# A condition-mixed LoRA layer: the last tiles' residual handed to GpSimd, and a bias product moved up

## The chip, the cores and the metric

The kernel runs on one core of one Trainium2 chip. The metric is the device time of one execution in microseconds. A median of several runs is given with the lowest and highest of them. One execution was also taken by the hardware profiler; its trace is what the rows below come from.

## What is computed

For x of 128 samples, 32 channels and 512 columns, and a condition of 128 by 128:

```python
h   = gelu(cond @ W0 + b0)
h   = gelu(h @ W1 + b1)
att = softmax(h @ W2 + b2)                       # 128 x 8
agg_w = einsum('bk,koi->boi', att, weight)       # a 32 x 32 matrix per sample
agg_b = att @ bias_k
y   = einsum('boi,bih->boh', agg_w, x) + agg_b[:, :, None]
res = y @ W_base.T + b_base                      # 512 -> 512
ax, probs = y @ A_w.T, softmax(y @ router_w.T)   # rank 16, 8 experts
mixed = sum_e probs[e] * (ax @ cores[e])
out = x + res + 2 * mixed @ B_w.T
```

Everything is float32 at the borders. The large products are made of three passes over high and low parts (float32r), so a product of high by high, high by low and low by high stands for one float32 product.

## The kernel before, in words

The rows of x, 4096 of them with 512 columns, are 32 tiles of 128 rows (four samples of 32 channels). A tile t and a half h (256 output columns each) go through these stages. `product(t, h)` multiplies the transposed x with the transposed W_base (half 0 also carries the 24 columns of A_w and the router), twelve passes into a PSUM bank. ScalarE copies that to `u_h` and VectorE subtracts it to get `u_l`. `mix_first` and `mix_second` multiply by the block matrix of the four samples, three passes. `tail(t)` adds the rank-16 part and the biases to both halves. VectorE then adds x and writes `out_sb`, and SP stores 256 KB per tile.

Every engine works through an order that is written out by hand; the engines meet at semaphores only. The work is done in pairs of tiles. The expert part of a pair runs on VectorE (`small_columns`, `routed`), ScalarE (`exps`, `high_zT`, `high_mT`), VectorE again (`low_zT`, `low_mT`), and `tail` of the pair waits for `low_mT`.

The front, up to about 10 us, computes the condition's attention and prepares the weights. TensorE's order is: a few warming products, the transposed condition, W0's product (into `pz`), filler transposes of the identity (`keep_busy`, their numbers are in `WARM`), W1's product, one filler, the transposes of W_base's first chunk, of A_w and the router, of the second chunk, of x's tile 0, then the logits (h2 by W2, and b2 by a one-row product of ones), the transposes of the mixing kernels and of x's tile 1, and `product(0, 0)`. ScalarE's order there is h1's and h2's Gelu, the table of Exp, `arT`'s copy, `high_w(1)`, `high_x(0)`, the Exp of the logits. VectorE's is `low_w(0)`, the low part of A_w and router, `low_w(1)`, `low_x(0)` in two halves (`xT_l`), the maximum of the logits (`cnmax`).

The end, tiles 26 to 31, is halved: `halves` lists the halves that VectorE adds x to by itself, in its order; `added` lists those that ScalarE copies from PSUM (`copy_half`) and to which GpSimd adds x in place. For the second halves of tiles 30 and 31, TensorE adds x itself, by a product of the identity with x in `mix_second`, and ScalarE only copies (`final_second`). SP's last store of tile 30 waits for that copy. The first half of tile 31 is stored by SP, the second by ScalarE's queue.

Of the kernel before, what the change touches and what calls it, by code (L numbers as in the profile page):

```python
# [7 lines left out]
ALU = mybir.AluOpType  # L8
ACT = mybir.ActivationFunctionType
AX_X = mybir.AxisListType.X  # L10

P = 128

WARM = {"first": 2, "start": 4, "condT": 3, "h1": 4, "h2": 1}


def adaln_ffn(nc, x, cond, W0, b0, W1, b1, W2, b2, weight, bias_k, W_base, b_base, A_w, B_w,
              router_w, cores, out):
    BATCH, CH, D = x.shape
    KC = W2.shape[1]  # L20
# [5 lines left out]
    LAST = TILES - 1  # L26
# [23 lines left out]
    LATE = TILES - 2  # L50
# [8 lines left out]
    with ExitStack() as ctx:  # L59
# [14 lines left out]
        ones_row = sb("ones_row", [1, P])  # L74

        cond_sb = sb("cond_sb", [P, P])
        condT = sb("condT", [P, P])
        W0_sb = sb("W0_sb", [P, P])
        W1_sb = sb("W1_sb", [P, P])
        W2_sb = sb("W2_sb", [P, KC])  # L80
        b0_col = sb("b0_col", [P, 1])
        b1_col = sb("b1_col", [P, 1])
        b2_row = sb("b2_row", [1, KC])
        h1T = sb("h1T", [P, P])
        h2T = sb("h2T", [P, P])
        cnmax = sb("cnmax", [P, 1])
# [72 lines left out]

        w_banks = [banks[:, b] for b in (0, 1, 2, 1)]  # L160
        arT = banks[:, R1, 0:DC * SM]
        kwrep_ps = banks[:, R1, 0:KO]
        attcol_ps = banks[:, R1, 0:TILES * KC]
        bwT = banks[0:2 * R, 3]
# [27 lines left out]


        halves = ((26, 0), (27, 0), (26, 1), (27, 1), (28, 1), (29, 0), (30, 0), (31, 0))
        added = ((28, 0), (29, 1))
        HALVED = halves[0][0]

        def half_no(t, h):
# [64 lines left out]
        @block.sync  # L263
        def _(sp):
            def load_wb(c):
                sp.dma_start(Wb_sb[:, c, :], W_base[c * P:(c + 1) * P, :]).then_inc(ld_wb[c], 16)

            def load_x(t):
                sp.dma_start(x_sb[:, t % XBUFS, :], x_t[t]).then_inc(ld_x[t % XBUFS], 16)

            def load_r(j):
                t, slot = 2 * j + EARLY, 2 * j % RBUFS * SPT
                wait_past(sp, xT_ok, 2 * j + 2 - RBUFS)
                for q in range(DC):
                    sp.dma_start(x_re[q * CH:(q + 1) * CH, slot:slot + 2 * SPT],
                                 x_q[q][:, t * SPT:(t + 2) * SPT]).then_inc(ld_r[j % (RBUFS // 2)], 16)

            sp.dma_start(cond_sb[:], cond).then_inc(ld_cond, 16)
            sp.dma_start(W0_sb[:], W0).then_inc(ld_w0, 16)
            sp.dma_start(W1_sb[:], W1).then_inc(ld_w1, 16)  # L280
            sp.dma_start(ar_sb[0:R, :], A_w).then_inc(ld_ar, 16)
            sp.dma_start(ar_sb[R:SM, :], router_w).then_inc(ld_ar, 16)
            load_wb(0)
            load_wb(1)
            load_x(0)
            load_x(1)
            load_wb(2)
            load_wb(3)
            for j in range(RBUFS // 2):
                load_r(j)  # L290

            sp.wait_ge(aggb_hl_ok, 2)
            for r, part in enumerate((0, 1, 0)):
                sp.dma_start(bias_rows[BIAS + r:BIAS + r + 1, :],
                             aggb_hl[:, part, :].bitcast(F32)).then_inc(rows_back, 16)
            sp.wait_ge(zeros_set, 1)
            sp.wait_ge(bb_l_ok, 1)
            sp.dma_start(tail_w[BIAS + 3:BIAS + NBIAS, :].bitcast(F32),
                         bb_hl[:].rearrange("p r o -> p (r o)").bitcast(F32)).then_inc(tail_rows, 16)
            for t in range(2, 4):  # L300
                load_x(t)
            sp.wait_ge(wsum_h_ok, 1)
            sp.wait_ge(wsum_l_ok, 1)
            for r, part in enumerate((0, 0, 1)):
                sp.dma_start(tail_w[BIAS + r:BIAS + r + 1, :].bitcast(F32),
                             wsum_hl[:, part, :].bitcast(F32)).then_inc(tail_rows, 16)
            for t in range(4, XBUFS):
                load_x(t)
            load_r(4)
            load_r(5)  # L310

            for t in range(TILES):
                if t < HALVED:
                    sp.wait_ge(final_ok, t + 1)
                elif t < LATE - 2:
                    sp.wait_ge(final_half_ok, max(half_no(t, 0), half_no(t, 1)))
                elif t < LATE:
                    sp.wait_ge(final_half_ok, half_no(t, 1 if t == 28 else 0))
                    sp.wait_ge(final_added_ok, t - LATE + 3)
                else:  # L320
                    sp.wait_ge(final_half_ok, half_no(t, 0))
                if t == LAST:
                    sp.dma_start(out_t[t][:, 0:OH], out_sb[:, t % OBUFS, 0:OH]).then_inc(stored[t % OBUFS], 16)
                else:
                    if t == LATE:
                        sp.wait_ge(final_act_ok, 1)
                    sp.dma_start(out_t[t], out_sb[:, t % OBUFS, :]).then_inc(stored[t % OBUFS], 16)
                if t + XBUFS < TILES:
                    load_x(t + XBUFS)
                if t % 2 == 0 and t // 2 + 6 < (TILES - EARLY) // 2:  # L330
                    load_r(t // 2 + 6)
            for j in range(OBUFS):
                sp.wait_ge(stored[j], 16 * (TILES // OBUFS + (1 if j == LAST % OBUFS else 0)))
# [146 lines left out]
        def _(pe):  # L480
# [54 lines left out]
            def mix_second(t):  # L535
                if t == 0:
                    pe.wait_ge(attcol_ok, 1)
                if t <= HALVED:
                    wait_past(pe, final_ok, t)
                elif t == 28:  # L540
                    pe.wait_ge(final_half_ok, half_no(26, 1))
                elif t == 30:
                    pe.wait_ge(final_half_ok, half_no(28, 1))
                else:
                    pe.wait_ge(u_l_ok, {27: u_no(30, 0), 29: u_no(30, 1), 31: u_no(31, 1)}[t])
                mix(t, 1, r1_bank(t))
                if t >= LATE:
                    pe.wait_ge(ld_x[t % XBUFS], 16 * (t // XBUFS + 1))
                    pe.matmul(banks[:, r1_bank(t), 0:OH], ident[:], x_sb[:, t % XBUFS, OH:O],  # L549
                              start=False, stop=False, skip_group_check=True)  # L550
# [30 lines left out]
            def keep_busy(n):  # L581

                for _ in range(n):
                    pe.transpose(banks[:, U0, 0:P], ident[:], ident[:])  # L584

            def transposes_w(c):
                pe.wait_ge(ld_wb[c], 16)
                for k in range(DC):
                    last = pe.transpose(w_banks[c][:, k * P:(k + 1) * P],  # L589
                                        Wb_sb[:, c].rearrange("p (d k) -> p k d", k=DC)[:, k, :], ident[:])  # L590
                last.then_inc(wT_ps, 1)
# [17 lines left out]
            pe.wait_ge(condT_ok, 1)  # L609
            pe.matmul(pz[:, P:2 * P], W0_sb[:], condT[:], start=True, stop=True).then_inc(h1_ps, 1)  # L610
            keep_busy(WARM["h1"])
            pe.wait_ge(ld_w1, 16)
            pe.wait_ge(h1_ok, 1)
            pe.matmul(pz[:, 0:P], W1_sb[:], h1T[:], start=True, stop=True).then_inc(h2_ps, 1)
# [7 lines left out]
            transposes_w(1)  # L622
            transposes_x(0)
            pe.wait_ge(ld_w2, 16)
            pe.wait_ge(ld_b2, 16)
            pe.wait_ge(ones_set, 1)
            pe.wait_ge(h2_ok, 1)
            pe.wait_ge(wsum_a_ok, 1)
            pe.matmul(pz[:, P:P + KC], h2T[:], W2_sb[:], start=True, stop=False)
            pe.matmul(pz[:, P:P + KC], ones_row[:], b2_row[:], start=False, stop=True)  # L630
            pe.matmul(wsum_bc, wsum_a[:].to_broadcast([SM, P]), ident[0:SM, 0:SM],
                      start=True, stop=True).then_inc(clog_ps, 1)
            pe.wait_ge(kw4_ok, 1)
# [3 lines left out]
            last.then_inc(kwrep_ps_ok, 1)  # L637
            transposes_x(1)
            product(0, 0)
            transposes_w(2)  # L640
            pe.wait_ge(sel_ok, 1)
            pe.wait_ge(kwrep_ok, 1)
# [73 lines left out]
        def _(act):  # L716
# [53 lines left out]
                               ACT.Copy).then_inc(half_copied, 1)  # L770

            def final_second(t):
                act.wait_ge(tail_ps, t + 2 if t == LAST else t + 1)
                act.wait_ge(stored[t % OBUFS], 16 * (t // OBUFS))
                act.activation(out_sb[:, t % OBUFS, OH:O], banks[:, r1_bank(t), 0:OH],
                               ACT.Copy).then_inc(final_act_ok, 1)
# [17 lines left out]
            high_w(1)  # L794
            high_x(0)
            act.wait_ge(cnmax_ok, 1)
            act.activation(cexp[:], pz[:, P:P + KC], ACT.Exp, bias=cnmax[:, 0:1],
                           accum_out=csum[:, 0:1]).then_inc(cexp_ok, 1)
            high_x(1)
            high_u(0, 0)  # L800
# [61 lines left out]
            copy_half(28, 0)  # L862
            high_mT(15)
            copy_half(29, 1)
            final_second(LATE)
            final_second(LAST)
            act.wait_ge(final_act_ok, 2)
            act.dma_start(out_t[LAST][:, OH:O], out_sb[:, LAST % OBUFS, OH:O]).then_inc(stored[LAST % OBUFS], 16)

        @block.vector  # L870
        def _(dve):
# [110 lines left out]
            low_w(1)  # L982
            low_x(0)
            dve.wait_ge(clog_ps, 1)
            dve.tensor_reduce(cnmax[:], pz[:, P:P + KC], AX_X, ALU.max, negate=True).then_inc(cnmax_ok, 1)
            dve.wait_ge(kwrep_ps_ok, 1)
            dve.tensor_copy(kwrep[:].rearrange("p k o -> p (k o)"), kwrep_ps).then_inc(kwrep_ok, 1)
            dve.wait_ge(cexp_ok, 1)
# [108 lines left out]
```

## Time and profile before

| | us |
|---|---|
| median of 3 runs | 154.01 (153.72 to 154.39) |
| the profiled execution | 153.74 |
| its span, first to last instruction | 151.9 |
| TensorE busy in the span | 147.5 |
| VectorE / GpSimd / ScalarE busy | 132.2 / 118.5 / 77.8 |

The span lies inside the device time; 1.84 us of the profiled execution are outside it. Times in the trace are from the span's start. TensorE's matmuls are pipelined and their ends are modelled, so a start, and the start of a weight load, says more than a duration; engine names are PE (matmul), PEld (weight load), DVE (VectorE), ACT (ScalarE), POOL (GpSimd), SP (SyncE), and a name with a q is that engine's queue of issues.

### The profile page before, as it was taken

The page shows a single profiled execution, that of the slowest core. Times are in us where ns is not written, and L with a number is a line of the kernel's source. Part 1 is how long each engine was busy: PE and PEld are TensorE (multiplying, and loading weights), DVE is VectorE, ACT ScalarE, POOL GpSimd, SP SyncE. Part 2 cuts the span into 40 slices and gives each one's busy share as a digit, 9 for nine tenths or more (in the row PEclk, how much of TensorE's full clock was granted, in tenths as well). Part 3 has the DMA queues.
Part 4 walks back from the last instruction along what each step waited for, and adds up shares of the span by engine and source line. Part 5 has one row for each costly group of instructions (what it writes and reads, how often), then busy time and mean ns, then how long its engine had stood idle before and what let it go on. Part 6 is the DMA issues. An engine that isn't in the chain of part 4 may idle for free.

```text
span 151.9 us, 3635 instructions
## 1 busy us (share of the span) xinstructions
PE 147.5 (97%) x1161; PEld 144.9 (95%) x1161; DVE 132.2 (87%) x274; ACT 77.8 (51%) x237; POOL 118.5 (78%) x164
## 2 busy tenths in 40 slices
PE   7999999999999999999999999999999999999992
PEld 6899999899999999999999999999999999999981
DVE  4389979999999997999999999999999999877872
ACT  2567677554546272644446462726444464624441
POOL 7864787989898989898787879797887878796030
PEclk9999999999999999999999999999999999999999
DMA  3999943189999996858393927666343525030306
GB/s 73 272 280 185 192 77 141 52 262 199 240 268 235 304 236 222 214 172 243 108 274 110 254 91 227 192 203 217 138 138 107 173 73 188 19 139 4 138 30 246
DMA packets 27552, 26.34 MB, mean 173 GB/s; under 512 B 2756, under 2 KB 18884, under 8 KB 27534
## 3 DMA queue, kind: packets, MB, share of 16 engines
q1 hardware_dynamic: 26764, 25.87, 63.1%
q8 instruction: 9, 0.15, 0.5%
q0 software_dynamic: 192, 0.11, 0.4%
q10 hardware_dynamic: 578, 0.14, 0.4%
q14 instruction: 9, 0.07, 0.2%
HBM read 17.67 MB, written 8.39 MB: 171 GB/s over the span
## 4 chain that ended last, share of the span: by engine, by line
PE 92%; DVE 4%; issue 1%; ACT 1%; DVEq 0%; ACTq 0%
PE banks L507 59%; PE banks L518 15%; PE banks L575 5%; PE pz L556 2%; PE banks L584 2%; PE pz L564 2%; DVE z L917 2%; PE banks L589 1%; PE pz L565 1%; PE banks L602 1%; DVE u_l L873 1%; PE banks L596 1%; PE banks L549 1%; DVE tail_w L1029 0%; PE pz L610 0%
## 5 line engine op out<-in xcount | busy, mean ns | idle before, releaser
L507 PE MATMUL banks<-WT_h,xT_h 128*128 128x280 f32 (+1 forms) x256 | 75.1, 293 | 0.2 <-DVE u_l L873 0.2
L507 PE MATMUL banks<-WT_l,xT_h 128*128 128x280 f32 (+1 forms) x256 | 73.2, 286 | 0.0
L507 PE MATMUL banks<-WT_h,xT_l 128*128 128x280 f32 (+1 forms) x256 | 73.1, 286 | 0.0
L730 ACT ACTIVATE u_h<-banks 128x280 fp32r<-128x280 f32 (+1 forms) x64 | 25.2, 393 | 47.0 <-PE banks L507 46.7
L507 PEld LDWEIGHTS banks<-WT_h,xT_h 128*128 128x128 f32 x256 | 48.1, 188 | 0.5 <-DVE u_l L873 0.3
L507 PEld LDWEIGHTS banks<-WT_l,xT_h 128*128 128x128 f32 x256 | 48.2, 188 | 0.0
L507 PEld LDWEIGHTS banks<-WT_h,xT_l 128*128 128x128 f32 x256 | 48.1, 188 | 0.0
L339 POOL TENSOR_TENSOR xT_l<-xT,xT_h 128x512 fp32r<-128x512 f32 x29 | 37.7, 1299 | 2.6 <-ACT xT_h L724 0.4
L882 DVE STREAM_TRANSPOSE xT<-x_re 128x512 f32<-128x512 f32 x30 | 33.2, 1106 | 0.3 <-issue 0.3
L873 DVE TENSOR_TENSOR u_l<-banks,u_h 128x280 fp32r<-128x280 f32 (+1 forms) x64 | 27.5, 430 | 5.8 <-ACT u_h L730 5.2
L917 DVE SCALAR_TENSOR_TENSOR z<-small,rinv,eprob 128x128 f32<-128x128 f32 x32 | 25.1, 824 | 1.6
L345 POOL TENSOR_TENSOR term<-kwrep,attcol 128x512 f32<-128x512 f32 x16 | 16.8, 1051 | 4.0 <-ACT attcol L803 2.8
L724 ACT ACTIVATE xT_h<-xT 128x512 fp32r<-128x512 f32 x30 | 18.7, 625 | 1.6 <-DVE xT L882 1.6
L379 POOL TENSOR_TENSOR A_l<-ablk,A_h 128x256 fp32r<-128x256 f32 x16 | 11.9, 745 | 9.4 <-ACT A_h L735 9.0
L518 PE MATMUL banks<-u_h,A_h 128*128 128x280 f32 (+1 forms) x64 | 18.4, 288 | 0.0
L518 PE MATMUL banks<-u_h,A_l 128*128 128x280 f32 (+1 forms) x64 | 18.3, 286 | 0.0
L518 PE MATMUL banks<-u_l,A_h 128*128 128x280 f32 (+1 forms) x64 | 18.2, 285 | 0.0
L935 DVE TENSOR_TENSOR out_sb<-banks,x_sb 128x512 f32<-128x512 f32 x26 | 17.6, 677 | 0.0
L741 ACT ACTIVATE eprob<-small,nmax 128x8 f32<-128x8 f32 x32 | 9.4, 295 | 9.5 <-DVE nmax L909 9.5
L575 PE MATMUL banks<-tail_w,tail_s 128*128 128x256 f32 x64 | 13.1, 286 | 0.0
L349 POOL TENSOR_TENSOR term<-term 128x256 f32<-128x256 f32 x16 | 11.8, 739 | 1.3
L518 PEld LDWEIGHTS banks<-u_h,A_h 128*128 128x128 f32 x64 | 12.1, 189 | 0.0
(131 smaller groups left out, 204.5 us busy)
## 6 DMA issues: line engine op xcount, KB each, us to landing
x_sb<-in_x_dram SPq DMA_DIRECT2D x32, 256.0 KB, 3.5
out_dram<-out_sb SPq DMA_DIRECT2D x31, 256.0 KB, 2.3
x_re<-in_x_dram SPq DMA_DIRECT2D x60, 128.0 KB, 5.2
Wb_sb<-in_L_ffn_W_base_dram SPq DMA_DIRECT2D x4, 256.0 KB, 4.1
W_sb<-in_L_cond_W_dram SPq DMA_DIRECT2D x2, 64.0 KB, 2.5
out_dram<-out_sb ACTq DMA_DIRECT2D x1, 128.0 KB, 1.9
out_dram<-out_sb SPq DMA_DIRECT2D x1, 128.0 KB, 2.0
cond_sb<-in_cond_dram SPq DMA_DIRECT2D x1, 64.0 KB, 2.2
```

The costliest lines, as they stand in the source:

```text
L339: pool.tensor_tensor(xT_l[:, t % TBUFS], xT[:, t % 2], xT_h[:, t % TBUFS].bitcast(F32), ALU.subtract).then_inc(xT_lp_ok, 1)
L345: pool.tensor_tensor(term[:], kwrep[:].unsqueeze(1).to_broadcast([P, 2, KC, CH]), attcol[:, 2 * p:2 * p + 2, :].unsqueeze(3).to_broadcast( ...
L379: pool.tensor_tensor(A_l[:, p % ABUFS].rearrange("p n t -> p (n t)"), ablk[:].rearrange("p n s o -> p (n s o)"), A_h[:, p % ABUFS].rearran ...
L507: last = pe.matmul(u_ps_of(t, h), a[:, t % TBUFS, c, :], w[:, c, h, 0:COLS[h]], start=(c == 0 and n == 0), stop=(c == DC - 1 and n == 2))
L518: last = pe.matmul(banks[:, bank, 0:COLS[h]], left[:, a, n, :], right[:, t % UBUFS, h, 0:COLS[h]], start=(m == 0), stop=(m == 2))
L575: last = pe.matmul(banks[:, bank, 0:OH], tail_s[:, t // 2 % 2, t % 2, :], tail_w[:, h * OH:(h + 1) * OH], start=False, stop=True, skip_gro ...
L724: act.activation(xT_h[:, t % TBUFS], xT_ps_of(t) if t < EARLY else xT[:, t % 2], ACT.Copy).then_inc(xT_h_ok, 1)
L730: act.activation(u_h[:, t % UBUFS, h, 0:COLS[h]], u_ps_of(t, h), ACT.Copy).then_inc(u_h_ok, 1)
L873: return dve.tensor_tensor(out_, whole, high.bitcast(F32), ALU.subtract)
L882: dve.transpose(xT[:, t % 2].rearrange("p c (s i) -> p c s i", s=SPT), x_re[:, slot:slot + SPT].rearrange("p s (d c) -> p c s d", c=DC)).t ...
L917: dve.scalar_tensor_tensor(out=z[:, n], in0=small[:, n, 0:R].unsqueeze(1).to_broadcast([P, E, R]), scalar=rinv[:, n:n + 1], in1=eprob[:, n ...
L935: dve.tensor_tensor(out_sb[:, t % OBUFS, :].rearrange("p (h o) -> p h o", h=2), banks[:, t % 4:r1_bank(t) + 1:r1_bank(t) - t % 4, 0:OH], x ...
```

## The change

Three things. The second half of tile 30 leaves TensorE's x product: ScalarE copies it as `copy_half(30, 1)`, and GpSimd adds x as the third of `added`; SP's store of tile 30 now waits for GpSimd. The second half of tile 31 stays as it was. The b2 product of the logits moves up, between W0's and W1's product, in place of one of the four fillers there; the logits get columns of bank 2 of their own (`clog`) for that, which stay open until W2's product. Because the third chunk of W_base is transposed into bank 2, `transposes_w(2)` now waits until the Exp has read the logits.

```diff
-WARM = {"first": 2, "start": 4, "condT": 3, "h1": 4, "h2": 1}
+WARM = {"first": 2, "start": 4, "condT": 3, "h1": 3, "h2": 1}
...
+        clog = banks[:, 2, 0:KC]
...
-        added = ((28, 0), (29, 1))
+        added = ((28, 0), (29, 1), (30, 1))
...
                     if t == LATE:
-                        sp.wait_ge(final_act_ok, 1)
+                        sp.wait_ge(final_added_ok, 3)
...
-                if t >= LATE:
+                if t == LAST:
                     pe.wait_ge(ld_x[t % XBUFS], 16 * (t // XBUFS + 1))
                     pe.matmul(banks[:, r1_bank(t), 0:OH], ident[:], x_sb[:, t % XBUFS, OH:O],
                               start=False, stop=False, skip_group_check=True)
...
             keep_busy(WARM["h1"])
+            pe.wait_ge(ld_b2, 16)
+            pe.wait_ge(ones_set, 1)
+            pe.matmul(clog, ones_row[:], b2_row[:], start=True, stop=False, skip_group_check=True)
             pe.wait_ge(ld_w1, 16)
...
             pe.wait_ge(ld_w2, 16)
-            pe.wait_ge(ld_b2, 16)
-            pe.wait_ge(ones_set, 1)
             pe.wait_ge(h2_ok, 1)
             pe.wait_ge(wsum_a_ok, 1)
-            pe.matmul(pz[:, P:P + KC], h2T[:], W2_sb[:], start=True, stop=False)
-            pe.matmul(pz[:, P:P + KC], ones_row[:], b2_row[:], start=False, stop=True)
+            pe.matmul(clog, h2T[:], W2_sb[:], start=False, stop=True, skip_group_check=True)
...
             product(0, 0)
+            pe.wait_ge(cexp_ok, 1)
             transposes_w(2)
...
-            final_second(LATE)
+            copy_half(30, 1)
             final_second(LAST)
-            act.wait_ge(final_act_ok, 2)
+            act.wait_ge(final_act_ok, 1)
...
```

The Exp and the maximum read `clog` instead of `pz`.

## Rows read from the trace of the kernel before

**Rows 1.** The page: busy time, granted clock in 40 slices, DMA issues.

```profile
PE 147.5 (97%) x1161; PEld 144.9 (95%) x1161; DVE 132.2 (87%) x274; ACT 77.8 (51%) x237; POOL 118.5 (78%) x164
...
PEclk9999999999999999999999999999999999999999
...
W_sb<-in_L_cond_W_dram SPq DMA_DIRECT2D x2, 64.0 KB, 2.5
```

**Rows 2.** Chain of waits, 0 to 30 us: start, us, what (count).

```profile
4.75 0.85 PE banks L584 x4
5.60 0.53 PE pz L614 x2
...
6.34 0.55 PE banks L589 x4
...
8.76 0.31 PE pz L630 x2
...
11.78 0.47 PE banks L589 x4
```

**Rows 3.** Timeline of the front: start, us, engine, line, what, idle before.

```profile
2.16 0.54 ACTq L781 DMA_DIRECT2D b_row<-in_L_cond_b_dram  x1
4.85 0.37 ACT L786 ACTIVATE h1T<-pz,b_col 128x128 f32<-128x128 f32 x1 [0.62 <-PE pz L610]
5.33 0.50 PEld L614 LDWEIGHTS pz<-h1T,W_sb 128*128 128x128 f32 x2
8.19 0.60 ACT L757 ACTIVATE WT_h<-banks 128x512 fp32r<-128x512 f32 x1
8.82 0.69 DVE L873 TENSOR_TENSOR WT_l<-banks,WT_h 128x512 fp32r<-128x512 f32 x1 [0.29 <-ACT WT_h L757]
9.43 0.41 DVE L873 TENSOR_TENSOR xT_l<-banks,xT_h 128x256 fp32r<-128x256 f32 x1
9.96 0.19 PEld L507 LDWEIGHTS banks<-WT_h,xT_h 128*128 128x128 f32 x1
10.28 0.27 ACT L797 ACTIVATE cexp<-pz,cnmax 128x8 f32<-128x8 f32 x1 [1.00 <-DVE cnmax L985]
```

**Rows 4.** Chain of waits, 130 to 152 us.

```profile
147.03 0.43 PE banks L549 x2
```

**Rows 5.** Timeline of the tail.

```profile
146.48 0.38 ACT L751 ACTIVATE tail_s<-pz 96x256 fp32r<-96x256 f32 x1 [0.43 <-PE pz L565]
146.89 0.42 DVE L873 TENSOR_TENSOR tail_s<-pz,tail_s 16x256 fp32r<-16x256 f32 x1 [0.31 <-ACT tail_s L751]
147.21 0.73 POOL L476 TENSOR_TENSOR out_sb<-out_sb,x_sb 128x256 f32<-128x256 f32 x1 [0.28 <-ACT out_sb L769]
147.42 0.30 PEld L575 LDWEIGHTS banks<-tail_w,tail_s 128*128 128x128 f32 x2 [0.36 <-issue]
147.97 0.38 ACT L775 ACTIVATE out_sb<-banks 128x256 f32<-128x256 f32 x1 [0.84 <-PE banks L575]
148.97 0.42 DVE L945 TENSOR_TENSOR out_sb<-banks,x_sb 128x256 f32<-128x256 f32 x1 [0.47 <-PE banks L575]
149.40 0.40 ACTq L868 DMA_DIRECT2D out_dram<-out_sb  x1
```

**Rows 6.** Timeline of SP's queue in the tail.

```profile
148.01 0.84 SPq L327 DMA_DIRECT2D out_dram<-out_sb  x2
149.42 0.33 SPq L323 DMA_DIRECT2D out_dram<-out_sb  x1
```

**Rows 7.** Stretches of 0.2 us; last two columns: DMA share and GB/s.

```profile
148.80:149.00 0.20, 0.15 (x2) 0.00 (x0) 0.03 (x1) 0.01 (x1) 0.00 (x0) 1.00 0.69 276
...
150.00:150.20 0.20, 0.00 (x0) 0.00 (x0) 0.00 (x0) 0.00 (x0) 0.00 (x0) 1.00 0.74 277
150.20:150.40 0.20, 0.00 (x0) 0.00 (x0) 0.00 (x0) 0.00 (x0) 0.00 (x0) 1.00 0.50 174
...
151.00:151.20 0.20, 0.00 (x0) 0.00 (x0) 0.00 (x0) 0.00 (x0) 0.00 (x0) 1.00 0.10 26
```

More of the change, by code:

```diff
@@ L772, in final_second @@
             def final_second(t):
-                act.wait_ge(tail_ps, t + 2 if t == LAST else t + 1)
+                act.wait_ge(tail_ps, t + 2)
                 act.wait_ge(stored[t % OBUFS], 16 * (t // OBUFS))
@@ L796, in _ @@
             act.wait_ge(cnmax_ok, 1)
-            act.activation(cexp[:], pz[:, P:P + KC], ACT.Exp, bias=cnmax[:, 0:1],
+            act.activation(cexp[:], clog, ACT.Exp, bias=cnmax[:, 0:1],
                            accum_out=csum[:, 0:1]).then_inc(cexp_ok, 1)
@@ L984, in _ @@
             dve.wait_ge(clog_ps, 1)
-            dve.tensor_reduce(cnmax[:], pz[:, P:P + KC], AX_X, ALU.max, negate=True).then_inc(cnmax_ok, 1)
+            dve.tensor_reduce(cnmax[:], clog, AX_X, ALU.max, negate=True).then_inc(cnmax_ok, 1)
             dve.wait_ge(kwrep_ps_ok, 1)
```

## The prediction, on record before the changed kernel ran

> **What bounds the kernel now.** I read the page first. TensorE is busy in 147.5 of 151.9 us, so whatever moves its last instruction moves the end, and whatever only frees another engine does not [rows 1]. The chain of waits comes next, for the two stretches that the change touches. In the front it runs on TensorE without a break from 1 us to 22 us [rows 2], which looks as if any product taken out there were saved. The timeline corrects that. The weight load for the first product of tile 0 starts at 9.96 us, and VectorE's first half of `xT_l` ends at 9.43 + 0.41 = 9.84 us [rows 3]. The same gap of 0.11 us stands between VectorE's `low_mT(15)` (146.89 + 0.42 = 147.31) and the weight load that waits for it (147.42) [rows 5], so the lag of such a release is 0.11 us and `product(0, 0)` is released by VectorE, not by the transposes ahead of it. VectorE's order before it is `low_w(1)` at 8.82, which waited 0.29 us for ScalarE, whose `high_w(1)` at 8.19 stands behind the Exp table, `h2T` and so W1's product [rows 3]. So one thing in the front counts: when W1's product is done.
>
> In the tail the reader is to look at the weight load of `tail(30)` at 147.42, idle for 0.36 us before it [rows 5]: TensorE had loaded the identity for x and had nothing released. After that TensorE runs densely to its last product, and VectorE's last add ends at 148.97 + 0.42 = 149.39 [rows 5]. Everything later is store: the issues at 149.40 and 149.42, bytes until about 151.02, and then the end of the span at 151.9 [rows 5 to 7].
>
> **Front, part 1: b2's product leaves the logits.** The chain has it at 0.31 us, two passes [rows 2]. Without it, TensorE reaches `product(0, 0)` up to 0.31 us sooner, but VectorE does not: 9.95 stays the earliest release. What it saves is put at nothing. If that cover were gone it would be worth up to 0.31 us.
>
> **Front, part 2: one filler less, b2's product ahead of W1's.** A filler transpose takes 0.85 / 4 = 0.21 us here, against 0.47 / 4 = 0.12 us for the transposes at 11.78 [rows 2]. The granted clock of the page reads 9 tenths or more in every slice [rows 1], yet the spacing is nearly double: this stretch runs at the 1.2 GHz level, the later one at 2.4 GHz. The four transposes from 6.34 us take 0.55, or 0.14 each [rows 2]: the step falls in them. No row shows a pair of eight-column passes at 1.2 GHz. The nearest row is b2's own pair at the 2.4 GHz level, 0.31 us in the chain, weights and lag included; I take that, for there is next to nothing to stream. From above: 0.53 us, W1's own pair at the slow level with all 128 columns [rows 2]. From below: 0.21, no dearer than the filler that it replaces. So W1's product is delayed by 0.31 - 0.21 = 0.10 us, between 0 and 0.32. It cannot be a gain: W1's weight load at 5.33 starts 0.11 us after `h1T` ended (4.85 + 0.37 = 5.22), so it already starts as soon as h1 lets it [rows 3]. The delay goes one for one through `h2T`, the table, `high_w(1)`, `low_w(1)` and `xT_l` to `product(0, 0)`; from there TensorE is dense and it reaches the end. Queued behind it on TensorE are the transposes of W and x, which have no slack against ScalarE either.
>
> The Trainium skill (TensorE: Matmul & The Clock Gate, LDWEIGHTS) states that a weight load is paid by its columns at 1.2 columns per ns, whatever the rows in use. An estimate by it is two loads of 107 ns and two streams of eight columns, some 0.23 us, and the delay would be 0.02 us instead of the value taken. No row of the slow stretch tests it.
>
> **Front, part 3: the waits.** The wait for b2 moves to 5.2 us. Its load was issued from ScalarE's queue at 2.16 for 0.54 us [rows 3]; with the 2.5 us to landing of the small loads around it it is there at about 4.7 [rows 1]. The issue itself isn't moved. The new wait of `transposes_w(2)` for `cexp_ok` stands at 11.6 us; the Exp starts at 10.28 and takes 0.27 [rows 3], so it costs nothing, with about a microsecond of cover. If it bit, `product(1, 0)` and the attention columns would queue behind it. The new place of the logits in bank 2 costs nothing, the same operations read it.
>
> **Tail, part 1: x's product of tile 30.** Two passes go. They are not on the path: `tail(30)` waits for `low_mT(15)`, whose source is ScalarE's `tail_s` copy at 146.48 [rows 5]. Without them the load starts at 147.31 + 0.06 to 0.11, so 0 to 0.05 us are won; I take 0.05. The idle time grows from 0.36 us to about 0.7. If the `tail_s` chain had been early, the pair would be worth its 0.43 us in the chain [rows 4]; that is the other end.
>
> **Tail, part 2: x added by GpSimd.** `copy_half(30, 1)` does what `final_second(30)` did, at 147.97 for 0.38 us [rows 5]. Less the 0.05 it ends at 148.30. GpSimd starts about 0.10 later and takes 0.73 [rows 5]: 149.13. Nothing is queued ahead of it (its previous add ended at 147.94) and nothing behind. SP issues the store 0.07 later, at 149.20 (previous case: add done 147.94, issue 148.01) [rows 5, 6]. Before, it issued it at 148.52, the second of the two issues that end at 148.85 [rows 6]. So tile 30's store is 0.68 us later, and behind it on SP's queue stands the first half of tile 31, issued at 149.42 before [rows 6] and now about 0.4 us after 149.20, at 149.6. ScalarE's own issue at 149.40 moves by the 0.05 alone.
>
> What the later store is worth is a matter of bytes. Bytes of a store begin about 0.86 us after its issue: 148.01 to the slice at 148.8; 149.40 to the slice at 150.2, half full. Tiles 29 and 30 went through back to back, from about 148.86 to 150.15, so two tiles take 1.29 us; then there was a lull, and tile 31 (half of that, in two stores) ended near 151.02 [rows 7]. Now tile 30's bytes begin at 149.20 + 0.86 = 150.06 and tile 31's follow without a lull: 150.06 + 1.29 = 151.35, that is 0.33 us later than 151.02. The other ends: a store that hides altogether (-0.05, what TensorE won), and one whose whole 0.68 us is passed on.
>
> **Sum.** Front 0 + 0.10, tail +0.33 (the 0.05 is in it): +0.43 us. The profiled execution took 153.74 us, 1.84 of it outside the span, and is 0.27 us under the median 154.01. It would become 154.17, and the median 154.4, or +0.3%. This is a forecast of no change: about 0.5% (0.77 us) is what a measurement of this kernel can tell from none.
>
> **Rivals.** *A: the late store is hidden and b2 costs no more than its filler.* For it: lulls in the stores. Against it: the lull is only some 0.15 us (0.26 and 0.50 of two slices of 0.2 us) [rows 7]. It gives 154.0 to 154.1.
>
> *B: the removed products are worth what the chain shows.* 0.31 at the front and up to 0.43 at the tail against 0.38 for the store (the full 0.33 + 0.05): 154.01 - 0.36 = 153.65. Against it: both stand before a release by VectorE that they don't move.
>
> *C: slower, by the clock.* The step from 1.2 to 2.4 GHz falls near 6.5 us now [rows 2]. TensorE had then run transposes and a few products with hardly a gap. One full transpose becomes two passes with eight columns. If the step came only after `transposes_x(0)`, twelve transposes at 0.12 us each would take 1.4 us more, of which the 0.31 taken out ahead of `product(0, 0)` covers a part: it would begin 1.1 us later. With the tail's 0.33 this is 154.01 + 1.43 = 155.4. It decides from about 1.5 us of slip on (0.75 us more on TensorE, 0.31 of it covered). Nothing in the rows says that the step is near an edge; nothing excludes it.
>
> *D: the clock steps up earlier.* If it did so by W1's product, W1's pair takes 0.27 instead of 0.53, everything behind it gains 0.26, and the result is 154.1; a gain in all only with more than the chain offers. The Trainium skill (TensorE: Matmul & The Clock Gate, Part 4) says that transposes don't count as activity as products do, which would favour D over C, for a product replaces a transpose. The trace disagrees in part: the step comes between transposes.
>
> *E: slower, by the stores.* Tile 30's store and tile 31's halves get in each other's way, 0.68 instead of 0.33, and b2 costs 0.32: 155.0.
>
> **Chances.** Forecast 0.55, A 0.17, B 0.09, C 0.07, D 0.05, E 0.07. The forecast's own range is 154.2 to 154.7. With A, B, D and E and a spread of the medians of some 0.3 us, the range is 153.6 to 155.0; it leaves out C and the ends. Faster by over 0.5%: 0.06, from B and what I haven't seen. Slower by over 0.5%: 0.13, C and most of E. Within: 0.81.
>
> **What the profile after would show.** W1's weight load near 5.4, `h2T` and the Exp table 0.1 later, `product(0, 0)` near 10.06 though the transposes before it end near 9.75; `tail(30)` at the same distance from `low_mT(15)` with 0.7 us idle; GpSimd's third add from 148.4 to 149.2, SP's last two issues 0.4 us apart and the second after ScalarE's own; bytes without a lull until 151.4. It is wrong if `product(0, 0)` begins before 9.9, if transposes stay 0.21 us apart after 6.9, or if the last byte still comes 1.6 us after VectorE's last add (149.39 to 151.02).

## The result and the profile after

| | before | after |
|---|---|---|
| median of 6 executions, us | 153.88 (153.72 to 154.39) | 156.35 (154.34 to 157.25) |
| ratio | | 1.0079 (95% interval 1.0052 to 1.0107) |
| the profiled execution, us | 153.74 | 154.34 |
| its span, us | 151.9 | 152.5 |

The change makes the kernel slower. Two numbers say it, and they answer different questions: the ratio compares only executions within 1.5% of the fastest of their kernel, and of the changed kernel three of six lie outside that. The six are 154.34, 155.48, 155.51, 157.19, 157.22 and 157.25 us, with mean granted clocks of 1.000, 0.998, 0.998 and three times 0.995. The profile is of the shortest. So it shows 0.6 us of loss and can't show the 1 to 3 us more that the others have; those took a profile of a long execution.

First the shortest execution. Its front, in the timeline (start, us, engine, line, what, idle time before), answers to [rows 3]:

```profile
4.79 0.37 ACT L788 ACTIVATE h1T<-pz,b_col 128x128 f32<-128x128 f32 x1 [0.56 <-PE pz L611]
5.25 0.47 PEld L615 LDWEIGHTS banks<-b_row,ones_row 1*128 1x128 f32 x2 [0.33 <-issue]
5.74 0.30 PEld L618 LDWEIGHTS pz<-h1T,W_sb 128*128 128x128 f32 x2
6.31 0.56 PEld L590 LDWEIGHTS banks<-ident,Wb_sb 128*128 128x128 f32 x4 [0.20 <-DMA Wb_sb<-in_L_ffn_W_base_dram]
6.33 0.37 ACT L791 ACTIVATE h2T<-pz,b_col 128x128 f32<-128x128 f32 x1 [1.18 <-PE pz L618]
7.58 0.75 PE L590 MATMUL banks<-ident,Wb_sb 128*128 128x128 f32 x4
8.36 0.60 ACT L759 ACTIVATE WT_h<-banks 128x512 fp32r<-128x512 f32 x1
8.99 0.69 DVE L875 TENSOR_TENSOR WT_l<-banks,WT_h 128x512 fp32r<-128x512 f32 x1 [0.31 <-ACT WT_h L759]
9.60 0.41 DVE L875 TENSOR_TENSOR xT_l<-banks,xT_h 128x256 fp32r<-128x256 f32 x1
10.13 0.19 PEld L508 LDWEIGHTS banks<-WT_h,xT_h 128*128 128x128 f32 x1 [0.21 <-issue]
```

W1's weights are loaded at 5.74 instead of 5.33 us, and b2's load stands behind 0.33 us of idle time. `product(0, 0)` begins at 10.13 instead of 9.96, again 0.11 to 0.12 us after VectorE's half of `xT_l` (9.60 + 0.41), and now TensorE idles 0.21 us for it: what was taken out of the logits came back as idle time.

Not all of the 0.17 us is b2's. Two rows of the kernel before stand against the ones above:

```profile
6.23 0.37 ACT L789 ACTIVATE h2T<-pz,b_col 128x128 f32<-128x128 f32 x1 [1.01 <-PE pz L614]
7.41 0.75 PE L589 MATMUL banks<-ident,Wb_sb 128*128 128x128 f32 x4
```

`h2T` is 0.10 us late (6.33 against 6.23), although W1's load is 0.41 late: its pair is loaded at the faster level (0.30 us against 0.50). ScalarE's `high_w(1)` starts 0.03 us after TensorE's second four transposes of W_base end, in both profiles (7.41 + 0.75 and 8.19; 7.58 + 0.75 and 8.36). These are 0.17 late, and ahead of the first four TensorE idled 0.20 us for W_base's first chunk, which had not landed. The change doesn't touch that load. In the four profiled executions with the old front (the kernel before, the tail alone, and the two last kernels of the table below) `product(0, 0)`'s load begins at 9.96, 9.72, 10.04 and 10.38 us. So one profile's 0.17 can't be put down to the change.

The tail, again the timeline, then stretches of 0.2 us with DMA share and GB/s in the last columns; they answer to [rows 5 to 7]:

```profile
147.04 0.42 DVE L875 TENSOR_TENSOR tail_s<-pz,tail_s 16x256 fp32r<-16x256 f32 x1 [0.31 <-ACT tail_s L753]
147.58 0.30 PEld L576 LDWEIGHTS banks<-tail_w,tail_s 128*128 128x128 f32 x2 [0.59 <-issue]
148.12 0.38 ACT L771 ACTIVATE out_sb<-banks 128x256 f32<-128x256 f32 x1 [0.83 <-PE banks L576]
148.58 0.73 POOL L477 TENSOR_TENSOR out_sb<-out_sb,x_sb 128x256 f32<-128x256 f32 x1 [0.49 <-ACT out_sb L771]
149.12 0.42 DVE L947 TENSOR_TENSOR out_sb<-banks,x_sb 128x256 f32<-128x256 f32 x1 [0.48 <-PE banks L576]
149.55 0.38 ACTq L870 DMA_DIRECT2D out_dram<-out_sb  x1
149.77 0.42 SPq L324 DMA_DIRECT2D out_dram<-out_sb  x1
```

```profile
150.00:150.20 0.20, 0.00 (x0) 0.00 (x0) 0.00 (x0) 0.00 (x0) 0.00 (x0) 1.00 0.00 0
150.20:150.40 0.20, 0.00 (x0) 0.00 (x0) 0.00 (x0) 0.00 (x0) 0.00 (x0) 1.00 0.85 328
...
151.40:151.60 0.20, 0.00 (x0) 0.00 (x0) 0.00 (x0) 0.00 (x0) 0.00 (x0) 1.00 0.98 343
151.60:151.80 0.20, 0.00 (x0) 0.00 (x0) 0.00 (x0) 0.00 (x0) 0.00 (x0) 1.00 0.14 41
```

`tail(30)` still starts 0.12 us after `low_mT(15)` (147.04 + 0.42). The idle time ahead of it grew from 0.36 to 0.59 us, and nothing was won: VectorE's last add is at 149.12, 0.15 later than before, what the front left. GpSimd's add ends at 149.31, and tiles 30 and 31 go out without a lull from 150.2 to 151.63. The last byte comes 2.08 us after ScalarE's last issue (149.55 to 151.63); before it was 1.62 (149.40 to 151.02). So of the 0.6 us, 0.15 were there before the tail began and 0.46 come from the stores.

### The profile page after: what moved, and what is told of

The parts are those of the page before. It is cut to its first block, busy times and chain, and to the rows that moved or that the text cites. A ratio compares the mean times of both kernels' runs of the same rounds, so it can differ in the third digit from the quotient of the medians.

```text
span 152.5 us, 3632 instructions
## 1 busy us (share of the span) xinstructions
PE 147.2 (96%) x1158; PEld 144.2 (95%) x1158; DVE 132.1 (87%) x274; ACT 77.9 (51%) x237; POOL 119.2 (78%) x165
## 4 chain that ended last, share of the span: by engine, by line
PE 91%; DVE 4%; issue 2%; ACT 1%; DVEq 0%; ACTq 0%
PE banks L508 59%; PE banks L519 15%; PE banks L576 5%; PE pz L557 2%; PE pz L565 2%; DVE z L919 2%; PE banks L590 2%; PE banks L585 1%; PE pz L566 1%; PE banks L603 1%; DVE u_l L875 1%; PE banks L597 1%; DVE tail_w L1031 0%; PE pz L611 0%; PE banks L623 0%
```

## The experiments

Every kernel was run beside the kernel before, on the same chip. There were three groups, each on a chip of its own: from the tail alone to the kernel before with three fillers (beside 35 executions of the kernel before), from the changed kernel's second profile to b2 behind W1 (beside 23), and the rest (beside 34). "Long" below is an execution over 155 us whose mean granted clock is 0.993 or more. The kernel before had none among 98 executions; five of them were over 155, but with a granted clock of 0.976 to 0.989, a different disturbance that three executions of other kernels here share. They are not counted as long. Long ones near 155.6 us are within the ratio's 1.5% and so in it; the medians of the changed kernel and of the one with one filler are single executions.

| kernel | executions | long | median of those up to 155 us | ratio (95%) |
|---|---|---|---|---|
| changed | 7 | 6 | 154.34 | 1.0079 (1.0052 to 1.0107) |
| tail alone | 12 | 0 | 154.12 | 1.0017 (1.0001 to 1.0033) |
| front alone | 12 | 3 | 153.89 | 1.0007 (0.9984 to 1.0031) |
| changed, b2 loaded first | 12 | 6 | 154.13 | 1.0037 (1.0011 to 1.0062) |
| before, three fillers | 12 | 0 | 153.81 | 0.9991 (0.9976 to 1.0006) |
| changed, four fillers | 12 | 6 | 154.16 | 1.0054 (1.0024 to 1.0085) |
| before, one filler | 6 | 5 | 154.66 | 1.0142 (1.0095 to 1.0189) |
| changed, b2 behind W1 | 12 | 2 | 154.27 | 1.0044 (1.0020 to 1.0068) |
| changed, b2 back at the logits | 11 | 1 | 154.44 | 1.0034 (1.0013 to 1.0056) |
| changed, b2 first, four fillers | 12 | 2 | 154.25 | 1.0045 (1.0019 to 1.0071) |
| tail reordered | 12 | 0 | 153.94 | 0.9996 (0.9983 to 1.0009) |
| tail alone, tile 30 in halves | 12 | 0 | 154.10 | 1.0013 (0.9998 to 1.0028) |

**The two parts by themselves.** The tail alone is the diff of `added`, `mix_second`, `final_second` and SP's wait; the front alone is the rest.

> The tail's part of the change alone (GpSimd adds x to tile 30's second half), the front as before. If the changed kernel's 156.35 us median comes from the front: about 0.45 us over the kernel before, mean granted clock 1.000 in every execution, no execution over 155. If it comes from the tail (TensorE idle 0.59 us ahead of the load for tail(30)): some executions at 155.5 to 157 as in the changed kernel, with a mean granted clock of 0.995 to 0.998.

Measured: 154.11 us, 153.91 to 154.79, none long. The ratio, 1.0017, amounts to 0.26 us. Its last byte comes 2.08 us behind ScalarE's last issue (149.15 to 151.23), as in the changed kernel. The mean granted clock was below 1 in several executions, 0.993 the lowest, and this was not expected; in its profile the column falls to 0.50 only after TensorE's last product, while the stores run:

```profile
151.00:151.20 0.20, 0.00 (x0) 0.00 (x0) 0.00 (x0) 0.00 (x0) 0.00 (x0) 0.50 1.01 353
```

So a mean of 0.995 says nothing of lost product time by itself.

> The front's part alone (b2's product in place of a filler, logits in bank 2), the tail as before. If the front is the cause: executions of two or three levels, some near 153.9 to 154.1, some 1.2 to 3 us longer, those with a mean granted clock under 1. If the tail is the cause: within 0.2 us of the kernel before, clock 1.000.

Measured: nine executions between 153.63 and 154.99, one at 155.22, two at 157.68 and 157.75. The long ones are the front's. The other nine have a median of 153.89; that of the 35 of the kernel before beside them is 153.86. The three long ones had a granted clock of 1.000, which the expectation had wrong.

**A profile of a long execution.** The changed kernel, unchanged:

> The changed kernel once more, for its profile, which may be of one of its long executions. If a long execution is a late step from 1.2 to 2.4 GHz in the front: a span of 153.7 or 155.4 us, the transposes 0.21 us apart far beyond 6.5 us and product(0, 0) 1.2 to 3 us later than 10.16, everything behind 13 us as before. If it is a fall of the clock in mid kernel or in the tail: the front as in the first profile and a stretch of products with starts 0.23 us instead of 0.12 us apart later.

Measured: 157.29 us, a long one. Its chain of waits in the front (start, us, what, count):

```profile
4.73 0.64 PE banks L585 x3
5.37 0.52 PE banks L615 x2
5.89 0.72 PE pz L618 x2
6.62 0.21 PE banks L585
6.83 0.85 PE banks L590 x4
...
9.35 0.85 PE banks L597 x4
...
12.44 2.43 PE banks L508 x12
14.87 0.47 PE banks L590 x4
```

The same chain in the short execution, and below it the one of a second long execution (157.24 us, the changed kernel with four fillers):

```profile
9.62 0.48 PE banks L597 x4
10.11 0.05 issue
10.16 1.79 PE banks L508 x12
```

```profile
12.64 2.18 PE banks L508 x12
14.82 0.47 PE banks L590 x4
```

The reader is to look at durations of equal work. Four transposes take 0.85 us at 6.83 and still at 9.35, that is 0.21 each, the 1.2 GHz level; `product(0, 0)` takes 2.43 us of the chain instead of 1.79 and ends at 14.87 instead of 11.95. The timeline inside it gives the moment: starts are 0.23 us apart until 14.11 and 0.13 from 14.31 on. There the clock steps to 2.4 GHz, nearly 8 us later than in the profile of before. The loss is 14.87 - 11.95 = 2.92 us, and the spans differ by 3.0 (155.5 to 152.5). Next to nothing is lost anywhere else. The second long execution has the same shape: its transposes and its first products are at the slow level, and `product(0, 0)` ends at 14.82. What the long executions near 155.6 us look like inside, no profile shows. And the page's clock row does not show the late step:

```profile
PEclk9999999999999999999999999999999999999998
```

How far does the moment move when the front is left alone? Of the four profiles with the old front, the tail alone has the earliest step, near 4.1 us: its four fillers are loaded in 0.47 us instead of 0.87. The tail alone with tile 30 in halves has the latest, near 7.0: its first four transposes of W_base are slow, its second four fast.

```profile
4.19 0.47 PEld L584 LDWEIGHTS banks<-ident 128*128 128x128 f32 x4
```

```profile
6.37 0.94 PE banks L591 x4
...
7.90 0.68 PE banks L591 x4
```

The other two have it near 5 and 6.4. So the moment moves by 3 us from execution to execution, and the profiles of short executions of all kernels here have it between 4.1 and about 7.2. In the three long ones that were profiled it comes at 13.9 to 14.3. In these three the step is not a little later but by some 7 us.

**Why b2's product costs more than 0.31 us.** Two theories: TensorE waits for b2's load, or it is the product itself. The edit puts the load first on ScalarE's queue.

```diff
+            act.dma_start(b2_row[:], b2.unsqueeze(0)).then_inc(ld_b2, 16)
             act.dma_start(b0_col[:], b0.unsqueeze(1)).then_inc(ld_b0, 16)
...
-            act.dma_start(b2_row[:], b2.unsqueeze(0)).then_inc(ld_b2, 16)
```

> The changed kernel, with b2's load the first of ScalarE's four instead of the fourth, so that TensorE does not wait 0.33 us for it at 4.9 us. If that wait makes the clock step late: mean clock 1.000 in nearly every execution and about 154.3 us. If it is the filler's missing columns, or the tail: the same spread of levels as the changed kernel, up to 157 us, though the gap at 4.9 us is gone.

Measured: six long ones of twelve. The idle time did not go. Weight loads, with b2 loaded first:

```profile
5.15 0.29 PEld L615 LDWEIGHTS banks<-b_row,ones_row 1*128 1x128 f32 x2 [0.31 <-issue]
5.46 0.30 PEld L618 LDWEIGHTS pz<-h1T,W_sb 128*128 128x128 f32 x2
```

in the front alone:

```profile
5.08 0.29 PEld L615 LDWEIGHTS banks<-b_row,ones_row 1*128 1x128 f32 x2 [0.17 <-issue]
```

and in the long execution:

```profile
5.30 0.50 PEld L615 LDWEIGHTS banks<-b_row,ones_row 1*128 1x128 f32 x2 [0.33 <-issue]
5.82 0.50 PEld L618 LDWEIGHTS pz<-h1T,W_sb 128*128 128x128 f32 x2
```

An idle time stands ahead of the one-row weight load in each, 0.31 to 0.33 us or 0.17. With the load of b2 first in the queue, issued at 0.76 us instead of 2.16, it is still 0.31: the theory of the DMA wait falls. What sets its length is the filler ahead of it, not the level of the pair behind it. Here are the three fillers, first with b2 loaded first, then in the front alone:

```profile
4.18 0.66 PEld L585 LDWEIGHTS banks<-ident 128*128 128x128 f32 x3
```

```profile
4.29 0.62 PEld L585 LDWEIGHTS banks<-ident 128*128 128x128 f32 x3
```

In both the pair behind is at the faster level (0.29 us). With b2 loaded first all three fillers are slow and the idle time is 0.31; in the front alone the last one is already faster and it is 0.17. And in the long execution the same time stands ahead of another load of few rows behind full ones, the first of 24 rows:

```profile
7.61 0.55 PEld L623 LDWEIGHTS banks<-ident,ar_sb 24*128 24x128 f32 x4 [0.33 <-issue]
```

This fits time inside TensorE (a weight load of few rows that isn't taken ahead of the products before it, as the full ones are), but only the pattern shows this; no run isolates it. The pair itself then takes 0.49 to 0.52 us at the slow level. W1's weights are loaded at 5.82 in the long execution instead of 5.33, 0.49 us late, where the forecast had 0.10. In the front alone and with b2 loaded first, where the step comes before the pair, it is 5.39 and 5.46. The Trainium skill (TensorE: Matmul & The Clock Gate, LDWEIGHTS) prices such a pair by its columns, an estimate of 0.23 us; the traces have over twice that.

**Which part of the front makes the step late?** Three fillers without b2's product there:

> The kernel before with three fillers instead of four ahead of W1's product and nothing in the place of the fourth, so TensorE idles 0.1 to 0.2 us for h1 there. If the filler's columns matter to the clock: levels above 155 us with a clock under 1 in some executions. If only a gap of 0.3 us or more does: as the kernel before, within 0.2 us.

Measured: 153.51 to 154.25 in twelve executions, none long. The missing filler by itself is not it. The fourth filler put back into the changed kernel:

> The changed kernel with its fourth filler back, ahead of b2's product. If the missing 128 columns of the filler let the step slip: no execution over 155 us, median 154.3 to 154.6. If the product of one row and eight columns itself, wherever it stands in the slow stretch, does it: as many executions at 155.4 to 157.2 as in the changed kernel (5 of 6).

Measured: six long of twelve, 155.64 to 158.33, so the filler doesn't cure it either. One filler instead of four, and no product of b2 there:

> The kernel before with one filler instead of four ahead of W1's product: TensorE has nothing for about 0.6 us there. If little work in that stretch is enough to make the clock step late: most executions 155 to 157.5 us. If it needs b2's product: as before, 153.9 us.

Measured: five long of six, TensorE idle for 0.77 us ahead of W1's load, and in the profile `product(0, 0)` at the slow level again:

```profile
12.33 2.33 PE banks L507 x12
```

So b2 is not needed for a late step; fillers taken out are enough. With three of them left TensorE idled 0.35 us at that place, and none of twelve was long. b2's product brings 0.31 us of idle time and two nearly empty passes to it; which of the two counts, no run shows.

b2's product behind W1's:

> The changed kernel with four fillers, and b2's product directly behind W1's instead of ahead of it. W1's product is back at 5.39 us. If the cost is the late W1 product and the thin stretch ahead of it: about 154.3 us (the tail's 0.25 to 0.45 is left) and no execution over 155. If b2's product anywhere ahead of the step does it: long executions remain.

Measured: two long of twelve (155.76 and 155.85), none at 157. In the same group, with the same four fillers, b2 ahead of W1 had six of twelve: better, not clean, and twelve against twelve don't prove it. b2's product back behind W2's, all else of the change kept:

> The changed kernel with b2's product back behind W2's (its logits stay in bank 2, the wait for the Exp stays, three fillers stay). If b2's product in the stretch at 1.2 GHz is what makes the step late: no execution over 155 us, and what is left is the tail's, 154.1 to 154.4. If bank 2, the new wait or the tail together with the front do it: long executions as in the changed kernel.

Measured: one long of eleven (155.77), where none was expected. Six of seven for the changed kernel against this speak for b2's place and not for bank 2 or the wait for the Exp, but the changed kernel was not run in this group. Its three fillers are the same as in the kernel that had none in twelve. Last, b2 loaded first and four fillers:

> The changed kernel with b2's load first and four fillers: neither a wait for b2 nor a missing filler is left, only b2's two passes ahead of W1's product and the delay that they make. If these passes are enough: long executions (155.4 to 157.3) in a third to a half of the runs. If wait and missing filler act together and either is enough: about 154.2 us, none long.

Measured: two long of twelve (155.58, 155.68), and two more over 155 at a granted clock of 0.976 and 0.978, as the kernel before had beside them. A sixth instead of a third to a half, so it may be that wait and filler matter a little after all, or the chip: in this group b2 back at the logits had one of eleven. Twelve executions cannot say.

Over all, kernels with b2's product ahead of W1's had 23 long executions of 55; those with it at the logits and at least three fillers had 1 of 157, the kernel before among them. By group, b2 ahead of W1 against all kernels with the old front or one filler less in it: 9 of 24 against 0 of 59, then 7 of 13 against 0 of 23, then 2 of 12 against 0 of 58; the changed kernel's first six, 5 against 0 of 6, are in no group. That the new front makes long executions is shown; that b2's place is all of it is not. The two kernels that keep the logits in bank 2, with the new wait for the Exp, and have b2 elsewhere had 3 long ones of 23; with the logits in `pz` and at least three fillers there was none in 146. Bank 2 and the wait were never taken out by themselves.

**The tail.** Tile 30 stored in halves:

```diff
+                elif t == LATE:
+                    sp.dma_start(out_t[t][:, 0:OH], out_sb[:, t % OBUFS, 0:OH]).then_inc(stored[t % OBUFS], 16)
+                    sp.wait_ge(final_added_ok, 3)
+                    sp.dma_start(out_t[t][:, OH:O], out_sb[:, t % OBUFS, OH:O]).then_inc(stored[t % OBUFS], 16)
```

> The tail's part alone, but with tile 30's first half stored as soon as VectorE has it and the second behind GpSimd's add. If the tail's loss is tile 30's late bytes: the last byte at 1.3 us instead of 1.5 behind the last copy, half of the loss gone, +0.1 to +0.2 us against the kernel before. If it is GpSimd's add on the path to the end: +0.25 us or more, as with the whole store.

Measured: ratio 1.0013 (0.9998 to 1.0028), 154.10 us. It names no winner: the whole store had 1.0017 (1.0001 to 1.0033), on another chip, and half of the loss gone, as expected, can't be seen in that. The bytes answer more sharply than the time: ScalarE's last issue is at 149.82 and the last byte at about 151.54, 1.72 us later.

```profile
149.82 0.38 ACTq L870 DMA_DIRECT2D out_dram<-out_sb  x1
```

```profile
151.40:151.60 0.20, 0.00 (x0) 0.00 (x0) 0.00 (x0) 0.00 (x0) 0.00 (x0) 1.00 0.69 231
151.60:151.80 0.20, 0.00 (x0) 0.00 (x0) 0.00 (x0) 0.00 (x0) 0.00 (x0) 1.00 0.01 0
```

That is 0.10 over the kernel before instead of 0.46, so in the traces the loss behind the last issue is tile 30's late bytes.

A version that might beat both: the old front, and TensorE's idle time ahead of `tail(30)` filled with tile 31's mix.

```diff
             mix_second(30)
+            mix_second(31)
             tail(30)
-            mix_second(31)
+            add_x(31)
             tail(31)
```

> The front of the kernel before; the tail of the change, with tile 31's mix_second moved into TensorE's 0.4 us of idle time ahead of tail(30), and tile 30 stored in halves, the second behind tile 31's first. TensorE's last product some 0.35 to 0.5 us earlier than before. If TensorE's end sets the time: 153.4 to 153.5 us. If the bytes of the last three stores do (from tile 29's first byte on without a lull): about 0.2 us below the kernel before, 153.7; if the halves cost issue time: as before.

Measured: 153.94 us, ratio 0.9996 (0.9983 to 1.0009): no gain. ScalarE's last copy starts at 148.73 instead of 148.99, though `low_mT(15)` starts 0.09 us later (146.98, 146.89 in [rows 5]), so TensorE's end did come 0.35 us sooner. SP's last issues and the bytes:

```profile
149.16 0.33 SPq L323 DMA_DIRECT2D out_dram<-out_sb  x1
149.54 0.46 SPq L325 DMA_DIRECT2D out_dram<-out_sb  x1
```

```profile
148.60:148.80 0.20, 0.09 (x1) 0.00 (x0) 0.09 (x1) 0.07 (x1) 0.20 (x1) 1.00 0.05 10
...
151.00:151.20 0.20, 0.00 (x0) 0.00 (x0) 0.00 (x0) 0.00 (x0) 0.00 (x0) 1.00 0.46 149
```

From about 148.95 to 151.1 the stores of tiles 29 to 31 run without a lull. They begin when GpSimd's add of tile 29 lets them, and that was not moved. The bytes set the end here, not TensorE: counted from `low_mT(15)`, the last byte (151.09, before 151.02) came only 0.02 us sooner.

## Why the prediction was wrong, step by step

- **What bounds the front.** Right at its end: `product(0, 0)` is released by VectorE in both short profiles, and b2's passes taken out ahead of it bought nothing (the front alone: 1.0007, 0.9984 to 1.0031, one execution of 155.22 among them). Further back the prediction named `h2T` and the Exp table. The rows show `high_w(1)` released by TensorE's transposes, with ScalarE a few hundredths of a us behind, and these can wait for W_base's first chunk. W1's product is ahead of both, but it isn't the only thing that counts. In the long execution the cover is gone: the load of `product(0, 0)` is at 12.02, and VectorE's half of `xT_l`, begun at 10.87, was long done.
- **The price of b2's product in its new place.** Wrong in size. It was put at 0.31 us less a filler, from the same pair at 2.4 GHz in the middle of other products. The runs show about 0.32 us idle ahead of it and 0.5 for the pair at 1.2 GHz; W1's load came 0.41 and 0.49 us late against 0.10, outside the range of 0 to 0.32. In the short execution the step came ahead of W1's pair and gave most of it back: 0.10 was left at `h2T`. That this equals the forecast is luck, for the old front has steps from 4.1 to 7.0 us too.
- **The wait for b2.** It costs nothing that the runs show; moving the load changed nothing.
- **The clock.** The failed step. The forecast took the step of the clock as a fixed moment near 6.5 us and gave its slip 0.07, although it named it (C) and said that nothing excluded it. Six of the changed kernel's 7 executions are long. In the one that was profiled the late step cost 2.92 us, over twice C's 1.1 us: C had the step right behind `transposes_x(0)`, and it came near the end of `product(0, 0)`. The moment isn't fixed in the kernel before either (4.1 to 7.0 us with the old front), and one trace can't show that. The Trainium skill (TensorE: Matmul & The Clock Gate, Part 1) states that the number of slow products varies from run to run of the same kernel; the runs agree, with the changed kernel's step near 5.7 us in its short profile and near 14.2 in its long one. Read with the thinner stretch that the diff makes, that would have been a reason for much more than 0.07.
- **x's product of tile 30.** The cover was right, the 0.05 us were not there: the load of `tail(30)` keeps its lag of 0.11 to 0.12, and TensorE idled 0.59 us ahead of it, not 0.7.
- **Tile 30's store.** Right in mechanism, 0.46 instead of 0.38 behind the last issue. The two tiles took 1.4 us for their bytes, not 1.29.
- **Sum.** For the profiled execution 154.17 was forecast and 154.34 measured, near because a W1 load four times as late as forecast met an early step. For the median 154.4 was forecast and 156.35 measured; most of the difference is the clock, which no term of the sum held.

## What to carry to other kernels

Work that is idle for the data flow may still carry the clock: three fillers fewer made five of six executions long. Before a product in the slow first microseconds is moved, thinned or replaced, run the kernel a dozen times and look at the single times, since a median or one profile can miss a second level of 1 to 3 us. To see whether TensorE has stepped up, compare the spacing of equal instructions, not the granted clock's column. And a freed engine near the end is worth nothing while the last stores follow each other without a lull: count the bytes backwards from the last one first.

## What was not expected of the hardware

- The step to 2.4 GHz came between about 4.1 and 7.2 us in the profiles of short executions and between 13.9 and 14.3 in the long ones, with the granted clock's column at 1.00 ahead of it in all. Executions with long times had means of 0.995 to 1.000.
- A weight load of one row, ahead of a product in the slow stretch, stood behind 0.31 to 0.33 us of idle time when the filler ahead of it was slow and 0.17 when it was faster, where the fillers' full weight loads followed each other with none.
- Why long executions gather near 155.6 and 157.2 us, and why moving b2 behind W1 left two near 155.8, stays open.
